# Keys and queries in a tile of their own, with products, scores and cross products on block-diagonal operands of two heads

**Trace summary.** One profiled execution on the slowest core, in us unless ns is written; L12 is line 12 of the kernel. 1 busy time (PEld: TensorE's weight loads), 2 busy tenths in 40 slices (PEclk: granted clock), 3 DMA queues, 4 the chain that ended last, 5 costly groups with the idle time before them and its releaser, 6 DMA issues. The chain is left out here.

```text
span 7080.9 us, 176655 instructions
## 1 busy us (share of the span) xinstructions
PE 5011.9 (71%) x58695; PEld 3311.0 (47%) x58695; DVE 5420.1 (77%) x15973; ACT 3320.2 (47%) x7234; POOL 3639.8 (51%) x4232
## 2 busy tenths in 40 slices
PE   5666766666667666667666626888888888888877
PEld 4555555455555555555555523344444444444433
DVE  5889888888898888888888855666666666666665
ACT  4554455445544554455444513444444444444444
POOL 3778777877787778787877761111111111111110
PEclk8877777787777778787777757888888888888888
DMA  4666666666666666666666641111111111111111
GB/s 121 164 159 163 168 164 155 168 167 165 155 168 169 160 158 167 167 167 157 164 168 159 161 123 42 45 45 45 48 45 45 45 45 45 45 45 45 47 45 36
DMA packets 1197390, 804.68 MB, mean 114 GB/s; under 512 B 1049827, under 2 KB 1101699, under 8 KB 1188484
## 3 DMA queue, kind: packets, MB, share of 16 engines
q1 hardware_dynamic: 1134212, 610.21, 36.1%
q10 hardware_dynamic: 62464, 185.09, 8.2%
HBM read 490.57 MB, written 304.55 MB: 112 GB/s over the span
## 5 line engine op out<-in xcount | busy, mean ns | idle before, releaser
L469 POOL TENSOR_TENSOR qp<-qp,ab 128x512 f32<-128x512 f32 (+7 forms) x1024 | 980.0, 957 | 75.3
L474 POOL TENSOR_TENSOR qp<-qp,pt 128x512 f32<-128x512 f32 (+7 forms) x1024 | 961.6, 939 | 80.2
L1778 DVE TENSOR_REDUCE nmax<-w_bank 128x1 f32<-128x512 f32 x1024 | 643.0, 684 | 405.7 <-PE w_bank L1360 401.3
L851 DVE SCALAR_TENSOR_TENSOR p_bank<-y,conv_w,p_bank 128x128 f32<-128x128 f32 x3072 | 825.5, 347 | 50.7 <-ACT p_bank L668 22.8
L1315 POOL TENSOR_TENSOR ot<-ot,ln_w 128x1024 f32<-128x1024 f32 x64 | 150.7, 2355 | 1143.2 <-ACT ot L1617 1143.2
L535 PE MATMUL d_bank<-st 64*32 64x80 f32 x16384 | 493.5, 289 | 340.6 <-issue 315.0
L471 POOL TENSOR_TENSOR pt<-qp,vb 128x512 f32<-128x512 f32 (+7 forms) x1024 | 724.3, 707 | 11.4 <-DVE vb L928 9.3
L507 PE MATMUL d_bank<-xd,kt 32*64 32x128 f32 x7936 | 354.7, 328 | 455.9 <-DVE st L869 392.1
L1320 POOL TENSOR_TENSOR x1b<-x,bias 128x256 f32<-128x256 f32 x64 | 46.3, 723 | 1165.7 <-DVE bst L1874 1165.7
L599 PEld LDWEIGHTS p_bank<-xnT,wqkv 128*128 128x128 f32 x4096 | 548.4, 216 | 187.6 <-issue 187.6
L599 PE MATMUL p_bank<-xnT,wqkv 128*128 128x128 f32 x4096 | 597.1, 306 | 43.1 <-ACT st L681 34.9
(11 more groups left out here) (219 smaller groups left out, 11656.1 us busy)
## 6 DMA issues: line engine op xcount, KB each, us to landing
db<-decay_dram SPq DMA_DIRECT2D x124, 1024.0 KB, 12.3
prod_dram<-prod ACTq DMA_DIRECT2D x128, 640.0 KB, 7.9
kp<-prod_dram SPq DMA_DIRECT2D x512, 80.0 KB, 2.6
qp<-prod_dram SPq DMA_DIRECT2D x256, 160.0 KB, 2.9
a_dram<-at ACTq DMA_DIRECT2D x64, 512.0 KB
ab<-a_dram SPq DMA_DIRECT2D x64, 512.0 KB, 5.8
v_dram<-vt ACTq DMA_DIRECT2D x64, 512.0 KB
vb<-v_dram SPq DMA_DIRECT2D x64, 512.0 KB, 5.7
```

The costliest lines, as they stand in the source:

```text
L469: link(nc.gpsimd.tensor_tensor(q, q, ab[:, g, r:r + 1, :].to_broadcast([128, w, DV]), ALU.mult), 1)
L474: link(nc.gpsimd.tensor_tensor(q, q, pt2[:, 0:w], ALU.add))
L851: nc.vector.scalar_tensor_tensor(out=zz, in0=y[:, j % Y_BANKS, i, :, tap:tap + C], scalar=conv_w[:, m, tap:tap + 1], in1=zz, op0=ALU.mult, ...
L1778: nc.vector.tensor_reduce(nmax[:, n:n + 1], bank[:], AX.X, ALU.max, negate=True).then_inc(freed, 1)
```

**Starting point.**

- median of 3 runs: 7066.73 us (7064.23 to 7087.93)
- the profiled execution's own time: 7082.73 us
- its span: 7080.9 us
- busy share of the span, PE / PEld: 71% / 47%
- busy share of the span, DVE / ACT / POOL: 77% / 47% / 51%
- from 1000 to 3800 us: PE, DVE, ACT, POOL busy: 1868.42, 2493.64, 1393.55, 2214.70 us
- granted TensorE clock there, DMA share: 0.79, 0.66

**Reference program.**

```python
def step(S, inp):                       # 512 tokens, 16 sequences, 16 heads, state 64 x 64
    qt, kt, vt, at, bt = inp
    err = jnp.einsum('bhij,bhj->bhi', S, kt) - vt
    S = at[..., None] * S - bt[..., None, None] * (err[..., None] * kt[:, :, None, :])
    o = jnp.einsum('bhij,bhj->bhi', S, qt)
    return (S, o)
...
x = x + _L0_attn_ref(xn, ...) + _L0_ffn_ref(xn, ...)
xn = _layernorm(x, axis=-1)
x = x + _L1_attn_ref(xn, ...) + _L1_ffn_ref(xn, ...)
```

**Patch.** The queries and keys move out of `st` (which keeps one copy of the keys) into `kq`, where each head pair has 64 columns: keys and queries of the even head on the upper 64 rows, those of the odd head on the lower 64, zeros elsewhere. `sc` is laid out in the same way. Matmuls in the three stages then take both heads, or two pairs of sequences, at a time. ScalarE writes each half of the rows in an instruction of its own. The bias of the gates is added by four matmuls of 8 rows and 128 columns in place of one of 1 row and 512 columns, and the gates share the buffer of the products.

```diff
-SLOT = DV + 2 * C
+SLOT = DV + C
...
-        xo = prod[:].rearrange("p b c -> p (b c)")[:, 0:HD]
+        xo, at = (prod[:].rearrange("p b c -> p (b c)")[:, HD * i:HD * i + HD] for i in range(2))
...
-        sc = sb("sc", [128, 2, HP, 2 * C])
+        sc = sb("sc", [128, H, 4 * C])
+        kq = sb("kq", [128, GB, HP, 4 * C])
...
             def products(s, n, g):
-                pe.wait_ge(silu_done, CONV_BANKS * s + 5)
+                pe.wait_ge(keys_placed, s + 1)
...
-                            for par in range(2):
-                                at_ = 32 * (2 * hpo + par)
-                                slot_ = st[g][64 * par:64 * par + 64, b, 2 * hq + hpo, :]
-                                mm = nc.tensor.matmul(d_bank[b % 2][at_:at_ + 32, ROW * hq:ROW * hq + ROW],
-                                                      slot_[:, DV:DV + 2 * C], slot_[:, 0:ROW], start=True, stop=True)
+                            mm = nc.tensor.matmul(d_bank[b % 2][64 * hpo:64 * hpo + 64, ROW * hq:ROW * hq + ROW],
+                                                  kq[:, b, 2 * hq + hpo, :], st[g][:, b, 2 * hq + hpo, :], start=True, stop=True)
...
             def gate(s, g, j):
-                nc.tensor.matmul(bank[:], ones[:], ba[:, 512 * j:512 * j + 512], start=False, stop=True).then_inc(f_filled, 1)
+                for i in range(4):
+                    row = ident[0:HD // 128, 4 * j + i:4 * j + i + 1].to_broadcast([HD // 128, 128])
+                    mm = nc.tensor.matmul(bank[:, 128 * i:128 * i + 128], row, ba[:], start=False, stop=i == 3)
+                mm.then_inc(f_filled, 1)
...
             def scores(s, g):
                 for hp in range(HP):
-                    for par in range(2):
-                        for q in range(4):
-                            later = st[g][64 * par:64 * par + 64, 2 * q:2 * q + 2, hp, DV:DV + 2 * C]
-                            mm = nc.tensor.matmul(banks[par][32 * q:32 * q + 32, 2 * C * hp:2 * C * hp + 2 * C],
-                                                  z[64 * par:64 * par + 64, hp, 2 * C * q:2 * C * q + 2 * C],
...
+                    for q in range(4):
+                        later = kq[:, 2 * q:2 * q + 2, hp, :].rearrange("p b (e u t) -> p u b e t", e=4, u=2)[:, 1]
+                        mm = nc.tensor.matmul(bank[32 * q:32 * q + 32, 4 * C * hp:4 * C * hp + 4 * C],
+                                              z[:, hp, 2 * C * q:2 * C * q + 2 * C], later, start=True, stop=True)
...
             def cross(s, n, g):
-                        for q in range(4):
-                            mm = nc.tensor.matmul(bank[32 * q:32 * q + 32, DV * k:DV * k + DV],
-                                                  sc[32 * q:32 * q + 32, h % 2, h // 2, :],
-                                                  xe[32 * q:32 * q + 32, DV * h:DV * h + DV], start=True, stop=True)
+                        for rows in (slice(0, 64), slice(64, 128)):
+                            mm = nc.tensor.matmul(bank[rows, DV * k:DV * k + DV], sc[rows, h, :], xe[rows, DV * h:DV * h + DV],
+                                                  start=True, stop=True)
...
             def silu(s, g, j):
-                if j == 0 and due(8 * (s - 1)):
-                    act.wait_ge(p_filled, 8 * (s - 1))
-                if j == 2 and due(s):
+                if j == 0 and due(s):
+                    act.wait_ge(p_filled, 8 * s)
                     act.wait_ge(f_filled, scores_use(s - 1) + 2)
...
-                    nc.scalar.activation(st[g][:, :, 4 * j:4 * j + 4, DV + C:DV + 2 * C],
-                                         bank.rearrange("p (h b t) -> p b h t", h=4, b=GB), ACT.Silu).then_inc(silu_done, 1)
+                    for par in range(2):
+                        rows = slice(64 * par, 64 * par + 64)
+                        last = nc.scalar.activation(kq[rows, :, 4 * j:4 * j + 4, 2 * C * par + C:2 * C * par + 2 * C],
+                                                    bank[rows].rearrange("p (h b t) -> p b h t", h=4, b=GB), ACT.Silu)
+                    last.then_inc(silu_done, 1)
...
             def place_keys(s, g):
-                nc.scalar.activation(st[g][:, :, :, DV:DV + C], z[:, 0:HP, :].rearrange("p h (b t) -> p b h t", b=GB),
-                                     ACT.Copy, scale=float(DK) ** -0.5).then_inc(keys_placed, 1)
+                keys = z[:, 0:HP, :].rearrange("p h (b t) -> p b h t", b=GB)
+                for par in range(2):
+                    rows = slice(64 * par, 64 * par + 64)
+                    nc.scalar.activation(kq[rows, :, :, 2 * C * par:2 * C * par + C], keys[rows], ACT.Copy, scale=float(DK) ** -0.5)
+                nc.scalar.activation(st[g][:, :, :, DV:DV + C], keys, ACT.Copy, scale=float(DK) ** -0.5).then_inc(keys_placed, 1)
...
             def masked_scores(s, g):
-                for par in range(2):
-                    bank = filled(scores_use(s), par)
-                    at_ = bank[:, 0:2 * C * HP].rearrange("p (h c) -> p h c", h=HP)
+                bank = filled(scores_use(s), 1)
+                at_ = bank[:].rearrange("p (h b e t) -> p b h e t", h=HP, b=2, e=2)
+                to = sc[:].rearrange("p (h e) t -> p h e t", e=2)
+                for q in range(4):
+                    rows = slice(32 * q, 32 * q + 32)
                     for b in range(2):
-                        last = nc.scalar.activation(sc[:, par, :, C * b:C * b + C], at_[:, :, C * b:C * b + C], ACT.Copy,
-                                                    scale=batch_mask[:, b:b + 1])
-                    last.then_inc(f_freed, 1)
+                        first = 32 * (q % 2) + C * b
+                        last = nc.scalar.activation(to[rows, :, :, first:first + C], at_[rows, b], ACT.Copy,
+                                                    scale=batch_mask[rows, b:b + 1])
+                last.then_inc(f_freed, 1)
...
-            def products(s, n, g):
+            def products(s, n, g, ahead):
+                if ahead:
+                    act.wait_ge(*dma_of(a_wr, n, g, 1))
...
             def gates(s, n, g):
+                if due(dma_of(p_wr, n, g, -2)[1]):
+                    act.wait_ge(*dma_of(p_wr, n, g, -2, 32))
```

More of the change, by code:

```diff
@@ L184, in layer0_recurrence @@
         ident = sb("ident", [128, 128])
-        ones = sb("ones", [1, 128])
         wqkv = sb("wqkv", [128, 2, 3 * HD])
@@ L188, in layer0_recurrence @@
         wbeta = sb("wbeta", [128, 2, H])
-        ba = sb("ba", [1, HD])
+        ba = sb("ba", [HD // 128, 128])
         bb = sb("bb", [H, 1])
@@ L201, in layer0_recurrence @@
         vt = sb("vt", [P, HD])
-        at = sb("at", [P, HD])
         st = [sb(f"st{g}", [128, GB, HP, SLOT]) for g in range(GROUPS)]
@@ L285, in _ @@
                 (wbeta[:], ins["wbeta"].rearrange("(k p) n -> p k n", p=128)),
-                (ba[:], ins["L0_attn_ba"].rearrange("(a n) -> a n", a=1)),
+                (ba[:], ins["L0_attn_ba"].rearrange("(a n) -> a n", n=128)),
                 (bb[:], ins["L0_attn_bb"].rearrange("(n a) -> n a", a=1)),
@@ L561, in scores @@
                 pe.wait_ge(keys_placed, s + 1)
-                banks = [use(scores_use(s), par) for par in range(2)]
+                bank = use(scores_use(s), 1)
                 held(pe, pe_passed)
                 for hp in range(HP):
-                    for par in range(2):
-                        for q in range(4):
-                            later = st[g][64 * par:64 * par + 64, 2 * q:2 * q + 2, hp, DV:DV + 2 * C]
-                            mm = nc.tensor.matmul(banks[par][32 * q:32 * q + 32, 2 * C * hp:2 * C * hp + 2 * C],
-                                                  z[64 * par:64 * par + 64, hp, 2 * C * q:2 * C * q + 2 * C],
[L570 to L573, removed]
+                    for q in range(4):
+                        later = kq[:, 2 * q:2 * q + 2, hp, :].rearrange("p b (e u t) -> p u b e t", e=4, u=2)[:, 1]
+                        mm = nc.tensor.matmul(bank[32 * q:32 * q + 32, 4 * C * hp:4 * C * hp + 4 * C],
+                                              z[:, hp, 2 * C * q:2 * C * q + 2 * C], later, start=True, stop=True)
+                mm.then_inc(f_filled, 2)
             def cross(s, n, g):
@@ L710, in key_rows @@
                     bank = filled(front2_use(s), 2 + j)
-                    nc.scalar.activation(kt[:, g, 512 * j:512 * j + 512], bank[:], ACT.Copy, scale=float(DK) ** -0.5).then_inc(f_freed, 1)
+                    nc.scalar.activation(kt[:, g, 512 * j:512 * j + 512], bank[:], ACT.Copy,
+                                         scale=float(DK) ** -0.5).then_inc(f_freed, 1 + j)
             def masked_scores(s, g):
-                for par in range(2):
-                    bank = filled(scores_use(s), par)
-                    at_ = bank[:, 0:2 * C * HP].rearrange("p (h c) -> p h c", h=HP)
+                bank = filled(scores_use(s), 1)
[3 more added lines that the diff above has]
+                    rows = slice(32 * q, 32 * q + 32)
```

(12 more changed lines are left out.)

**Predicted.** The prediction took the recurrence's loop through VectorE's wait for the cross products coming back from DRAM as the bound. Its sum was 62 slots x 1.6 us = +99 us, and it forecast 7160 us, range 7050 to 7240.

**Outcome.** The edit cost 1.1% of the run time.

| | before | after |
|---|---|---|
| median | 7077.33 us (4 runs) | 7155.29 us (4 runs) |
| range | 7064.23 to 7097.05 | 7152.36 to 7166.58 |
| span of the profiled execution | 7080.9 us | 7153.8 us |

Ratio 1.0112, 95% interval 1.0092 to 1.0132: the change makes the kernel slower by 78 us. TensorE's instructions fell by 15,616 (58,695 to 43,079), its busy time did not (5011.9 to 5039.6 us).

A forecast was written before the change was run, and what follows sets the result against it.

The forecast's parts named there:

- VectorE's wait for the cross product closes the loop and sets the period: Recurrence: VectorE stops each slot for cross products coming back from DRAM, 4.3 us each; what sits before that sets the period.
- The placing grows from 1.06 to 3 x 1.06 us: ScalarE, directly ahead of the cross product's copies: one placing of keys becomes three, 2.1 us more per slot.
- The second copy waited for TensorE only 1.11 us: ScalarE's copy of bank 1 of the cross product: it waited 1.11 us, and the last store goes 1.6 us later.
- Half the matmuls do not shorten the cross product: TensorE's cross product: half the matmuls on tiles twice as wide and high still take about 3.6 us.
- Halving would not have helped either: Cross product in each slot: even if TensorE's time for it halved, ScalarE would be the later one.
- The rival: ScalarE's narrow copies cost half, cross product halves, last store 1.5 us earlier, 6974 us; 0.19 for faster by over 0.5%.
- The split SiLU and maskings fall mostly into slack: ScalarE in each slot: four or more extra SiLU and masking instructions fall mostly in its slack; no size given.
- Fewer product matmuls shorten a stretch that VectorE does not wait for: TensorE's product stage in the recurrence: fewer matmuls shorten a stretch VectorE does not wait for; no size given.
- The sum, 62 slots x 1.6 us = 99 us: Whole recurrence: the last store going out 1.6 us later counts in full in 62 slots, +99 us.

**Why the prediction was right.**

The forecast was 7160 us (7050 to 7240) against 7155.29 measured; the way, the cause and roughly the size held. That the two times lie within 5 us of each other is in part luck: the forecast started from a median before of 7066.73 us and added 93, where the measured loss is 78 us on 7077.33 (74 us on the 7080.95 of 17 later runs of the kernel before). The low start and the high addition offset each other.

The main cause of the measured outcome is the placing of the keys: three ScalarE instructions of 1.06 us in place of one, directly ahead of the two copies that send the cross product on its way. Adding just two such placings to the kernel before, with TensorE's work as it was, gave 7155.03 us (ratio 1.0112); moving all three behind the copies in the changed kernel gave 7083.1 us (ratio 1.0007 to the kernel before). That is the same cause shown from both sides.

- *VectorE's wait for the cross product closes the loop and sets the period.* Right. The wait grew from 291.8 to 391.3 us over the 64 slots, and the last of the solves that need the cross product started 78.0 us later. What follows was 5.1 us shorter, so that the two profiled executions differ by 72.9 us. From 1000 to 3800 us the period grew from 64.35 to 65.58 us.
- *The placing grows from 1.06 to 3 x 1.06 us, since each instruction covers the same elements per partition.* Right: 1055 ns for one of 64 rows and 1057 ns for one of 128. The alternative, that narrow copies cost half, is out. The Trainium skill, page "ScalarE: Activation LUTs", section "What ACT_TABLE_LOAD costs", states one element per cycle and lane and, for a tile of 128 rows, 186 ns + 0.833 ns per element with immediate scale and bias. An estimate from that page for 1024 elements is 1039 ns; the trace is within 2% of it with 1057 ns at 128 rows, and with 1055 ns at 64.
- *The second copy waited for TensorE only 1.11 us, so the last store goes out 1.6 us later.* Right: 1.50 us in one slot (5.84 against 4.34 us after the start of the cross product), 1.63 us on average over the slots from 1000 to 3800 us, and back to 4.35 us in a slot with the placings behind. The 1.11 us were not all slack, though: 0.73 us pass between the two copies, with the issue of the first store in them, even in the changed kernel where TensorE had long been done. So 0.38 us were left. With one of the three placings moved the kernel took 7112.8 us, in between.
- *Half the matmuls do not shorten the cross product.* Right: 128 records in 3.64 us before, 64 in 3.53 us after, so one record went from 28 to 55 ns; from 1000 to 3800 us the cross product was busy 3.5 us per slot in both kernels. The reason given, that the small tiles ran side by side, was not tested by itself but fits. The projections use the whole array and had one record of 128 columns every 128 ns (16 in 2.05 us), so that 64 columns one after the other would take some 64 ns (an estimate). The small tiles took 28 ns, so more than two ran at once; the large ones took 55 ns. The Trainium skill, page "TensorEngine Tiling (Array Packing)", section "Key Properties", says that different tiles can execute in parallel; the trace agrees, with the 28 ns against 64.
- *Halving would not have helped either, since ScalarE would be later.* Right for the changed kernel: TensorE was done at 2033.09 and the second copy began at 2034.78, so 1.7 us of TensorE's time there were free.
- *The rival: if the narrow copies cost half and the cross product halved, the last store would leave 1.5 us earlier, 6974 us.* This sum was wrong. In the slot before, the last store could leave only 0.4 us earlier however fast TensorE was (the 0.38 us of slack), and even with narrow copies at half cost the three placings would have taken 2.1 us in place of 1.06. The kernel would not have become faster that way.
- *The split SiLU and maskings fall mostly into slack.* Right, with the word "mostly": both kinds of splits alone in the kernel before gave 7091.17 us, ratio 1.0013 (1.0000 to 1.0026).
- *Fewer product matmuls shorten a stretch that VectorE does not wait for.* In the main right. The stretch shrank from 13.3 to 7.8 us per slot, and ScalarE's wait for it fell from 411.8 to 165.8 us, yet the kernel with the placings behind was no faster than the kernel before. That is a net result: the splits in it cost some 10 us when alone in the kernel before, so a gain of that order from TensorE's shorter stages is not excluded.
- *The sum, 62 slots x 1.6 us = 99 us.* This is the term that was mis-sized. The store was 1.6 us later, but the period grew by 1.23 us only, and the loss was 78 us. VectorE's wait for the returned cross product did grow by 99.5 us, but only 72.1 us of that went away when the placings were moved behind the copies, with 72.2 us of time. The other 27.4 us stayed and were matched by a shorter wait elsewhere: VectorE's waits for TensorE in the state update, 60.7 us before and 29.3 us in the changed kernel, were 32.9 us there. The prediction saw the wait it lengthened and left out the other wait in the same loop. Why that one shrank is not settled; with only two placings added to the kernel before it fell too, by about half as much, to 44.4 us.

**What to carry to other kernels.**

Find the place where the bounding engine stops in every period, and follow it back to the last link that has slack; here that slack was 0.4 us of a visible wait of 1.11 us. Of 2.1 us of work put ahead of it 1.6 us showed up in the last store and 1.2 us in the period, while 2.5 us elsewhere on the same half-idle engine cost 10 us in the whole kernel. A wait between two instructions is slack only as far as the engine has nothing of its own to do in it. The order of an engine's instructions can matter more than its busy share: the same instructions in another order gave back 72 us.

Fewer and larger matmuls were no gain in themselves here: the cross product took as long as before, and the products, which did become shorter, were off the path. And an operand laid out in two halves of the partitions cost ScalarE, which fills it, one full-length instruction per half.

**What the runs showed of the hardware.**

- ScalarE's time went almost wholly by elements per partition: 591 ns for 64 x 512 and 601 ns for 128 x 512 (SiLU from PSUM), 1055 ns for 64 x 1024 and 1057 ns for 128 x 1024 (copy). The masking took 358 ns for 64 x 128 and 390 ns for 128 x 128.
- TensorE in float32, cross product: 32 x 32 tiles with 64 columns took 28 ns per record (3.64 us / 128), 64 x 64 tiles with 64 columns 55 ns (3.53 us / 64). Four times the array for twice the time per matmul, and half as many of them.
- Wider tiles made TensorE as a whole no less busy (5011.9 and 5039.6 us), though the products became shorter. The lines are the products before and after from 1000 to 3800 us (busy us, mean ns, idle before): 330.9 us for 43 slots became 292.6, and the idle time of 223.3 us, put down to issue, inside this stage fell to 28.0. What that gap is, is not settled; closing it made the kernel no faster.

```profile
L535 PE MATMUL d_bank<-st 64*32 64x80 f32 x11008 | 330.9, 288 | 242.5 <-issue 223.3 <-ACT prod L748 15.9
```

```profile
L531 PE MATMUL d_bank<-st,kq 128*64 128x80 f32 x5474 | 292.6, 274 | 38.9 <-issue 28.0 <-ACT prod L753 4.7
```
